# Clearing PSUM accumulator banks with a matmul of zeros on TensorE in place of a VectorE copy, in a graph attention kernel

**Profile.** One profiled execution on the slowest core, in us unless ns is written; L12 is line 12 of the kernel. 1 busy time (PEld: TensorE's weight loads), 2 busy tenths in 40 slices (PEclk: granted clock), 3 DMA queues, 4 the chain that ended last, 5 costly groups with the idle time before them and its releaser, 6 DMA issues. The chain is left out here.

```text
span 3056.4 us, 52535 instructions
## 1 busy us (share of the span) xinstructions
PE 2296.8 (75%) x12296; PEld 1507.5 (49%) x12296; DVE 2377.1 (78%) x11037; ACT 1248.3 (41%) x2770; POOL 830.9 (27%) x883
## 2 busy tenths in 40 slices
PE   3775697478888888827875888888888368748998
PEld 1444585234444444415664444444444246636777
DVE  5666666868888888897988788888888979876654
ACT  1776795242222222213454522222222224456654
POOL 0000000026666666510000166666666100000000
PEclk8999898689999999959997999999999689978999
DMA  1000700259999999807643489999999066445221
GB/s 27 1 1 3 287 9 6 81 169 280 281 279 282 285 280 279 264 0 179 180 121 89 146 277 285 280 283 280 280 274 286 24 145 180 138 129 220 81 62 39
DMA packets 418145, 519.14 MB, mean 170 GB/s; under 512 B 31943, under 2 KB 353090, under 8 KB 416450
## 3 DMA queue, kind: packets, MB, share of 16 engines
q0 software_dynamic: 66560, 274.39, 28.4%
q1 hardware_dynamic: 349996, 239.60, 27.0%
q10 hardware_dynamic: 1302, 1.80, 0.2%
HBM read 414.74 MB, written 100.93 MB: 169 GB/s over the span
## 5 line engine op out<-in xcount | busy, mean ns | idle before, releaser
L963 POOL DMA_INDIRECT rows<-row_table,idx x832 | 794.4, 955 | 781.0 <-POOLq L140 305.7
L1014 PE MATMUL z_ps<-xr,hot_ta 128*128 x2496 | 691.7, 387 | 222.2 <-DVE rows L1065 172.4
L1025 PE MATMUL z_ps<-rows,ident 128*128 128x256 f32 x1664 | 572.1, 426 | 7.2 <-issue 7.2
L1014 PEld LDWEIGHTS z_ps<-xr,hot_ta 128*128 128x128 bf16 x2496 | 244.0, 98 | 519.4 <-issue 389.6
L1065 DVE SCALAR_TENSOR_TENSOR rows<-rows,att_all 128x128 f32<-128x128 f32 x1664 | 432.8, 297 | 63.6 <-remote 33.1
L1090 DVE TENSOR_TENSOR rows<-z_ps,rows 128x256 f32<-128x256 f32 x832 | 348.7, 419 | 123.5 <-PE z_ps L1025 87.8
L1065 DVE SCALAR_TENSOR_TENSOR rows<-z_ps,att_all 128x128 f32<-128x128 f32 x1664 | 412.0, 282 | 21.5 <-issue 21.3
L1426 PE MATMUL acc_m<-xr,hot_m 128*128 x1984 | 296.3, 293 | 87.6 <-issue 47.9
L1036 ACT ACTIVATE spread_a<-spread_a,below 128x512 bf16<-128x512 bf16 x208 | 150.3, 722 | 416.9 <-PE z_ps L1025 344.6
L1426 PEld LDWEIGHTS acc_m<-xr,hot_m 128*128 128x128 f32 x1984 | 249.6, 195 | 134.9 <-issue 131.5
L1025 PEld LDWEIGHTS z_ps<-rows,ident 128*128 128x128 f32 x1664 | 255.1, 194 | 106.6 <-issue 11.3
(11 more groups left out here) (459 smaller groups left out, 3590.7 us busy)
## 6 DMA issues: line engine op xcount, KB each, us to landing
xr<-kept_rows SPq DMA_DIRECT2D x124, 512.0 KB
kept_rows<-rows SPq DMA_DIRECT2D x416, 128.0 KB
spread_a<-rel_rows SPq DMA_DIRECT2D x208, 128.0 KB
counts_line<-counts SPq DMA_DIRECT2D x1, 19550.0 KB
counts<-counts_line SPq DMA_DIRECT2D x6, 3200.0 KB, 10.2
rows<-row_table,idx POOLq DMA_INDIRECT x832
row_table<-xl_ring SPq DMA_DIRECT2D x50, 258.0 KB
rows<-row_table SPq DMA_DIRECT2D x32, 320.0 KB, 7.3
```

Source lines behind the costliest of these rows:

```text
L963: nc.gpsimd.indirect_dma_start(out=rows[:, u, :], out_offset=None, in_=table, in_offset=bass.IndirectOffsetOnAxis(ap=c.idx[:, n:n + 1], ax ...
L1014: nc.tensor.matmul(ps[:, n % Z, :], hot, tile[:, m, 0:HC], start=m == 0, stop=False, skip_group_check=True)
L1025: nc.tensor.matmul(ps[:, n % Z, HALF_C:HC], c.ident[:, :], rows[:, n % ROWS, HALF_C:HC], start=False, stop=True, skip_group_check=True).th ...
```

**Timings so far.**

| | before |
|---|---|
| time, median of 3 runs | 3058.17 us (3056.08 to 3061.88) |
| profiled execution: its own time, and its span | 3058.17 us, 3056.4 us |
| busy share of the span | PE 75%, DVE 78%, ACT 41%, POOL 27% |
| first message sum, first message matmul | 1390.9 us |
| second message sum, first message matmul to last copy | 2472.8 to 2662.3 us |
| L1426 PE message matmul, both layers | x1984, 296.3 us busy, 293 ns mean |
| L1426 PEld weight loads of it | x1984, 249.6 us busy, 195 ns mean |
| L1368 DVE write of zeros, both layers | x322, 180.3 us busy, 560 ns mean |
| L1448 ACT copy out of a bank, both layers | x332, 152.6 us busy, 486 ns mean |

**Task.**

```python
def _gatv2_layer(x, src, dst, Wl, bl, Wr, br, att, b):
    n = x.shape[0]
    xl = (x @ Wl + bl).reshape(n, H, C)            # H = 4, C = 128
    xr = (x @ Wr + br).reshape(n, H, C)
    s = leaky_relu(xl[src] + xr[dst], 0.2)
    e = einsum('ehc,hc->eh', s, att)
    m = segment_max(e, dst, num_segments=n)
    ex = exp(e - m[dst])
    alpha = ex / segment_sum(ex, dst, num_segments=n)[dst]
    out = segment_sum(alpha[:, :, None] * xl[src], dst, num_segments=n)   # the part that is touched
    return out.mean(axis=1) + b
```

**Patch.** The zeros are no longer written by VectorE. After each move TensorE itself does one bfloat16 matmul of zeros over the 387 columns of a bank with `start=True`, which overwrites them. The bank to clear is the next group's (offset 1 in place of `BANKS - 2` in `make_slots`), its address is loaded by TensorE's sequencer, 8 moves at a time (once in 24 slots), and TensorE waits for ScalarE to have taken move j - 6 before it issues the clearing of move j. VectorE's `empty_one` and the semaphore `emptied` go.

```diff
@@ make_slots
-                for k, at in ((BANKS - 2, 96), (BANKS - 1, 32)):
+                for k, at in ((1, 96), (BANKS - 1, 32)):
@@ gat_messages
+    AHEAD = 8
...
-                    banks, emptied = {}, [0]
-
-                    def empty_one(n):
-
-                        j = emptied[0]
-                        if j >= min(moves_of(n - BUFS), M_MOVES - (BANKS - 3)):
-                            return
-                        if j % M_STEP == 0:
-                            banks[0] = banks_at(96, j, mybir.EngineType.DVE)
-                        if j > 0:
-                            dve.wait_ge(s["taken"], j)
-                            dve.wait_ge(s["emptied"], j)
-                        nc.vector.tensor_copy(acc[:, bass.ds(banks[0][j % M_STEP], M_BANK * AGG)],
-                                              c.zeros[:, 0:M_BANK * AGG]).then_inc(s["emptied"], 1)
-                        emptied[0] = j + 1
-
                     for n in range(HALVES):
                         k, at = n % BUFS, n * M_PART
                         if n >= BUFS:
 
                             dve.wait_ge(s["used"], moves_of(n - BUFS))
-                            empty_one(n)
...
-                        if n >= BUFS:
-                            empty_one(n)
...
-                        if n >= BUFS:
-                            empty_one(n)
-                    for n in range(HALVES, HALVES + BUFS - 1):
-                        dve.wait_ge(s["used"], moves_of(n - BUFS))
-                        for _ in range(M_BANK):
-                            empty_one(n)
...
-                    sums_next, rows_next = sums_at(0), rows_at(0)
+                    def clears_at(j):
+                        return load(96, j, min(AHEAD, M_MOVES - j), mybir.EngineType.PE, (BANKS - 1) * BANK)
+
+                    sums_next, rows_next, clear_next = sums_at(0), rows_at(0), clears_at(0)
...
                         j = m // M_BANK
+                        if m % (AHEAD * M_BANK) == 0:
+                            clear = clear_next
+                        elif m % (AHEAD * M_BANK) == AHEAD * M_BANK - 2 and j + 1 < M_MOVES:
+                            clear_next = clears_at(j + 1)
...
                             last.then_inc(s["used"], 1)
-                            if j >= BANKS - 3:
-
-                                pe.wait_ge(s["emptied"], j - (BANKS - 3) + 1)
+                            if j >= BANKS - 2:
+
+                                pe.wait_ge(s["taken"], j - (BANKS - 2) + 1)
+                            nc.tensor.matmul(
+                                acc[:, bass.ds(clear[j % AHEAD], M_BANK * AGG)],
+                                c.zeros[:, 0:P], c.zeros[:, 0:M_BANK * AGG], start=True, stop=True,
+                                skip_group_check=True)
```

More of the change, by code:

```diff
@@ L1330, in gat_messages @@
             acc = inner.enter_context(nc.psum_tensor(fresh(nc, "acc_m"), [P, BANKS * BANK], F32))
-            with phase(nc, ones=0, plain=0, hot=0, loaded=BUFS, used=0, cleared=0, taken=0, emptied=0) as (block, s):
-                def banks_at(row, j, engine):
-                    return load(row, j, min(M_STEP, M_MOVES - j), engine, (BANKS - 1) * BANK)
+            with phase(nc, ones=0, plain=0, hot=0, loaded=BUFS, used=0, cleared=0, taken=0) as (block, s):
                 @block.sync
@@ L1440, in _ @@
                             n = min(M_STEP, M_MOVES - j)
-                            banks = banks_at(32, j, mybir.EngineType.Activation)
+                            banks = load(32, j, n, mybir.EngineType.Activation, (BANKS - 1) * BANK)
                             places = load(32, M_MOVES + j, n, mybir.EngineType.Activation,
```

**After the run.** Change in run time: +1.5%.

| | before | after |
|---|---|---|
| time, median of 4 runs each | 3057.12 us (3052.65 to 3061.88) | 3102.01 us (3100.2 to 3109.92) |
| ratio to before | | 1.0153, 95% interval 1.0136 to 1.0171 |
| first message sum, first to last weight load | 1390.9 to 1578.9: 188.0 us | 1404.1 to 1614.9: 210.8 us |
| second message sum, the same | 2472.8 to 2661.6: 188.8 us | 2523.6 to 2735.7: 212.1 us |

The change costs 44.9 us, and the two message sums together are 22.8 + 23.3 = 46.1 us longer. The profiled execution of the kernel after took 3132.4 us, 30 us over the median. The excess lies outside the message sums: the stages ahead of the first and ahead of the second were 13.2 and 14.8 us longer than in the trace of before. What follows is read inside the message sums.

A forecast was written before the change was run, and what follows sets the result against it. TensorE, with its register loads, was taken to bound the message sums: 2.72 + 0.36 + 0.14 = 3.2 us a half against 2.91, less overlap, about 30 to 36 us over 124 halves; forecast 3088 us, range 3035 to 3112.

The forecast's parts named there:

- TensorE with nothing from VectorE to wait for: Message sums: a half costs PE 2.72 us even when VectorE holds nothing up, since PE runs dry at register loads.
- the third register load: Message sums, TensorE: a third of a register load more a half, for the clears' addresses, adds 0.14 us.
- 2.67 clears: Message sums, TensorE: clearing matmuls added a half, at 0.10 to 0.16 us of sequencer issue each, 0.27 to 0.44 us.
- VectorE no longer bounds: Message sums: without its writes of zeros VectorE drops to roughly 1.6 us a half and bounds nothing.
- TensorE had little room: Message sums: each register load costs about 0.43 us in which PE runs dry, so a half needs 2.7 us.
- less what overlaps: Message sums: unsized deduction from the sum of 3.2 us a half against 2.91; 0.25 to 0.3 us was taken.
- The way to the other side: Message sums: sequencer runs ahead, hiding register loads; 2.3 to 2.5 us a half, about 2995 us; chance of faster 0.22.

**Why the prediction was right, with one term too small.**

The main cause: in the message sums of the changed kernel TensorE's instruction sequencer sets the pace. The change freed it of its waits for VectorE, worth 0.31 us a half of 8 slots, and gave it 0.68 us more to do. A half took 2.92 us before and 3.29 us after, 0.37 us x 62 halves x 2 layers = 46 us, against 44.9 us measured (3057.12 to 3102.01 us). The parts of it:

| part, us a half | by prediction | measured | shown by |
|---|---|---|---|
| TensorE with nothing from VectorE to wait for | 2.72 | 2.61 | clears and their loads left out: 613 message matmuls in 100 us |
| the third register load, one in three halves | 0.14 | 0.34 | all loads kept, and one clear in eight: 2.99 - 2.61, less 0.04 for those clears |
| 2.67 clears | 0.27 to 0.44 | 0.34 | the rest: 3.29 - 2.61 - 0.34; the 166 address instructions of a layer take 0.33 us a half in the trace |
| sum | 3.2 | 3.29 | 486 message matmuls in 100 us |

- **VectorE no longer bounds, and that gains little.** The prediction put VectorE at 47 of 50 us busy before and out of the way after; it went to 24.75 of 50. With the zeros off VectorE and on no other engine the kernel took 3042.8 us beside 3077.3 us for the kernel before on the same chip, so this half of the change is worth 34 us and no more. It was right.
- **TensorE had little room, because of its register loads.** The prediction read from the last undisturbed half of the trace of before that TensorE needs 2.72 us by itself, 0.9 us more than its matmuls at 0.116 us apart. It needs 2.61 us. Its two loads of 8 registers a half take 591 ns each, and no other instruction of the sequencer starts meanwhile. The prediction's 0.43 us a load was the time in which PE ran dry; what the sequencer loses is the load's 0.59 us and 0.06 us to the next instruction.
- **A clear costs the sequencer and not the array.** The prediction said so and estimated 0.10 to 0.16 us; 0.34 / 2.67 = 0.13 us was measured. With the clears cut from 387 to 16 columns the half still took 3.27 us. But it is not the issue of the matmul, as the prediction had it: with all 166 clears a layer at an address that the message matmul had just used, the kernel took 3042.64 us, as much as with no clears and none of their loads. What costs is the sequencer's instruction that works out a new address, 0.12 us from its start to the next instruction's in the trace.
- **The added register load was sized too small.** This is the term that missed: 0.14 us a half predicted, 0.34 measured, which is 25 us of the whole in both layers. A load of the clears' addresses comes from another partition of the table than the rest, and in every cycle both that load and the next one take 0.77 us in place of 0.59. The added load costs 0.65 us of the sequencer's time and these 2 x 0.17 us, 1.0 us in all, where the prediction took 0.43 us, the time PE runs dry at a load. That the sum still came out only 0.07 us short is in part luck: TensorE's own need was taken 0.11 us too large.
- **The size of the answer.** The sum of 3.2 us is 0.29 us over the 2.91 of before, and the prediction took 0.25 to 0.3 us, "less what overlaps", 30 to 36 us. No overlap shows: 0.35 us for the third load and 0.33 us for the address instructions, summed from the sequencer's own rows in the kernel after, make up the whole 0.68 us that was added. 0.29 us is 36 us and gives 3093 us; measured was a loss of 45 us, inside the range.
- **The way to the other side didn't open.** It was that, freed of the bank waits, the sequencer would run ahead and hide its loads, at 2.3 to 2.5 us a half. In the kernel after, the waits on VectorE are gone and PE still drains 0.2 to 0.4 us ahead of many groups, with "issue" as the reason. The sequencer has no lead in which to hide a load, as it is slower than the matmuls on average: by its rows it needs 0.142 us from slot to slot plus 0.65 us a load plus 0.105 us for the wait on the row transfer, 8 x 0.142 + 2 x 0.65 + 0.105 = 2.54 us a half even without clears (2.61 measured), against 1.86 us of matmuls.

What stays open is why a load from another partition than the last is slower, and whether it is the partition that counts or something else that differs between the two kinds of load; only that it happens, and by how much, is seen.

**What to carry to other kernels.**

When work moves onto an engine that reads its addresses from registers, cost it on the sequencer first: count the register loads, each at the duration that the trace shows for one like it, and one address instruction for each new address, and put that sum beside the engine's busy time, which shows none of it. An idle time whose reason is "issue", repeated at the places where registers are loaded, is the sign that the sequencer is the bound. Here a shorter matmul then gained next to nothing (3.27 us a half with clears of 16 columns, 3.29 with 387), and a matmul that reused an address already worked out cost nothing that shows. And before moving work off the busiest engine, find out how far behind the next bound lies: here it lay 0.31 us a half away, and the moved work cost 0.68.

**What the runs showed of the hardware that I had not expected.**

- Register loads of the table differ widely in time, and not only by the number of registers. On TensorE's sequencer 8 registers take 591 ns and 16 take 1109 ns, and merging two loads of 8 gained 0.14 us a half. But the last load of the clears' addresses in a layer brings 6 registers and takes 1001 ns, where those of 8 at the same change of partition take 0.77 us:

```profile
L1326 PEldq TENSOR_LOAD <-m_table x1: 1001/1001/1001, 2728.5 to 2728.5; - x1
```

ScalarE loads two sets of 8 registers from one partition for each 8 moves, one from column j and one from column 166 + j of the table, and they take 0.55 and 1.75 us in turn:

```profile
L1326 ACTq TENSOR_LOAD <-m_table x42: 544/1047/1774, 2518.8 to 2731.3; - x42
```

Why the two differ is open.

- Two loads in a row from different partitions of the table: the first after the change of partition takes 766 ns in place of 591, and so does the first one after the way back. With the merged loads of 16, the one that follows a load of the clears' addresses takes 1.28 to 1.35 us in place of 1.11.
- 166 clearing matmuls a layer on a TensorE that waits on its sequencer cost nothing that can be measured when they used an address already worked out: 3042.64 us beside 3042.8 us without them. With an address of its own each took 0.12 us of the sequencer.
